# Moving the low parts of the later weights from VectorE to GpSimd

## What was changed

GpSimd now makes the low part (`split_low`, line 474: `ring_l = raw - ring_h`, 128x768) of every weight from number `FIRST_BEHIND = U2 + 3 = 7` on: the last five shared units and all 80 ring units. It does so in a program of its own, in the order of the numbers, each as soon as ScalarE's high part is there. VectorE keeps numbers 0 to 6 and no longer waits for them ahead of the passes. ScalarE, TensorE and the loads are unchanged.

```diff
+        FIRST_BEHIND = U2 + 3
@@ gpsimd, behind base_shifted
+            def one_pass(b, stream):
+
+                streamed = [s for s, (kind, _) in enumerate(stream) if kind != "shared"]
+                for q in range(len(streamed)):
+                    no, places, _ = ring_job(b, q, streamed)
+                    split_low(nc.gpsimd, no, places)
+
+            pool.wait_ge(weight_split, FIRST_BEHIND)
+            for no in range(FIRST_BEHIND, U2 + U3):
+                split_low(nc.gpsimd, no, lead_places(no))
+            with pool.Fori(0, B - 1) as b:
+                one_pass(b, STREAM)
+            one_pass(B - 1, LAST_STREAM)
@@ vector
-            FIRST_BEHIND, WEIGH_AT = U2 + 3, U3 - 2
+            WEIGH_AT = U3 - 2
@@
-            dve.wait_ge(weight_split, FIRST_BEHIND)
@@ vector, one_pass, behind unit_hidden
-                    if s + 2 in streamed:
-                        no, places, _ = ring_job(b, streamed.index(s + 2), streamed)
-                        split_low(dve, no, places)
@@
-                    if first and FIRST_BEHIND + s < U2 + U3:
-                        split_low(dve, FIRST_BEHIND + s, lead_places(FIRST_BEHIND + s))
```

## The program it belongs to

```python
x = x + L0(x)   # x @ (sum_g y_g * weight_g * mask) + bias
x = x + L1(x)   # x @ W_base + b_base + LoRA, weighted over 8 experts
# L2: one expert (argmax), hidden 512
up, gate = x @ wu + bu, x @ wg + bg
x = x + (silu(up) * gate) @ wd + bd
# L3: two of 8 experts (top-2 weights) and one shared MLP, hidden 1024 each
def mlp(x, g, u, d): return (gelu(x @ g) * (x @ u)) @ d
x = x + sum_e w_e * mlp(x, *skill[e]) + mlp(x, *shared)
```

## Where the time went without the edit

| | |
|---|---|
| median of the unprofiled runs | 496.63 us |
| the profiled execution, its time | 495.83 us |
| the profiled execution, its span | 494.1 us |
| TensorE matmul busy | 489.1 us (99%) |
| VectorE busy | 360.0 us (73%) |
| of it, low parts of ring weights (L474, 80 of them) | 76.1 us |
| ScalarE busy | 176.5 us (36%) |
| GpSimd busy | 2.1 us (0%) |
| TensorE clock granted | 1.00 in every stretch |

### Its profile

One profiled execution on the slowest core, in us unless ns is written; L12 is line 12 of the kernel. 1 busy time (PEld: TensorE's weight loads), 2 busy tenths in 40 slices (PEclk: granted clock), 3 DMA queues, 4 the chain that ended last, 5 costly groups with the idle time before them and its releaser, 6 DMA issues.

```text
span 494.1 us, 6573 instructions
## 1 busy us (share of the span) xinstructions
PE 489.1 (99%) x2202; PEld 404.6 (82%) x2202; DVE 360.0 (73%) x584; ACT 176.5 (36%) x272; POOL 2.1 (0%) x8
## 2 busy tenths in 40 slices
PE   8999999999999999999999999999999999999997
PEld 7788887888888888888888888888888888888886
DVE  4887998658675879775868678867676764666664
ACT  5745233235342333333443323332534122333330
POOL 0010000000000000000000000000000000000000
PEclk9999999999999999999999999999999999999999
DMA  8832411611322102332323110252132200130001
GB/s 300 361 110 85 160 70 21 198 64 64 129 68 102 43 0 69 92 117 74 117 86 105 42 42 20 59 168 94 64 102 89 95 13 1 64 122 6 0 1 43
DMA packets 17011, 42.74 MB, mean 87 GB/s; under 512 B 8673, under 2 KB 8929, under 8 KB 16993
## 3 DMA queue, kind: packets, MB, share of 16 engines
q1 hardware_dynamic: 15120, 38.58, 22.9%
q10 hardware_dynamic: 1872, 3.93, 2.3%
HBM read 39.62 MB, written 2.10 MB: 84 GB/s over the span
## 4 chain that ended last, share of the span: by engine, by line
PE 95%; DVE 3%; DMA 1%; issue 0%; SPq 0%; ACT 0%; DVEq 0%
PE act_ps L220 10%; PE act_ps L222 10%; PE act_ps L221 10%; PE lin_ps L222 10%; PE lin_ps L221 10%; PE lin_ps L220 10%; PE out_ps L222 8%; PE out_ps L221 8%; PE out_ps L220 8%; PE aux_ps L222 2%; PE aux_ps L221 2%; PE aux_ps L220 2%; DMA w_raw<-w_dram 1%; PE aux_ps L423 1%; PE aux_ps L425 1%; PE aux_ps L428 1%
## 5 line engine op out<-in xcount | busy, mean ns | idle before, releaser
L499 ACT ACTIVATE act_out<-act_ps 128x512 f32<-128x512 f32 x96 | 57.4, 598 | 246.1 <-PE act_ps L222 238.7
L559 DVE SCALAR_TENSOR_TENSOR hid_f<-act_out,cur_mix,lin_ps 128x512 f32<-128x512 f32 x64 | 47.8, 746 | 68.7 <-PE lin_ps L222 68.7
L572 DVE TENSOR_TENSOR hid_l<-hid_f,hid_h 128x512 fp32r<-128x512 f32 x112 | 77.5, 692 | 3.9
L474 DVE TENSOR_TENSOR ring_l<-raw,ring_h 128x768 fp32r<-128x768 f32 x80 | 76.1, 951 | 0.1
L468 ACT ACTIVATE ring_h<-raw 128x768 fp32r<-128x768 f32 x80 | 66.9, 838 | 0.0
L570 DVE CAST hid_h<-hid_f 128x512 fp32r<-128x512 f32 x112 | 47.9, 427 | 5.0 <-DVE hid_f L556 0.7
L220 PE MATMUL act_ps<-x_h,ring_h 128*128 128x512 f32 x128 | 50.0, 390 | 0.4 <-DVE ring_l L474 0.4
L222 PE MATMUL act_ps<-x_l,ring_h 128*128 128x512 f32 x128 | 49.8, 389 | 0.0
L221 PE MATMUL act_ps<-x_h,ring_l 128*128 128x512 f32 x128 | 49.8, 389 | 0.0
L220 PE MATMUL lin_ps<-x_h,ring_h 128*128 128x512 f32 x128 | 49.8, 389 | 0.0
L221 PE MATMUL lin_ps<-x_h,ring_l 128*128 128x512 f32 x128 | 49.8, 389 | 0.0
(11 more groups left out here) (191 smaller groups left out, 822.0 us busy)
## 6 DMA issues: line engine op xcount, KB each, us to landing
raw<-w_dram SPq DMA_DIRECT2D x44, 768.0 KB, 4.3
w_raw<-w_dram SPq DMA_DIRECT2D x4, 512.0 KB, 6.1
out_dram<-out_sb ACTq DMA_DIRECT2D x7, 256.0 KB, 2.0
x_f<-x_dram ACTq DMA_DIRECT2D x3, 512.0 KB, 4.0
w_t<-w_blocks SPq DMA_DIRECT2D x48, 16.0 KB, 1.8
x_f<-x_dram SPq DMA_DIRECT2D x2, 256.0 KB, 7.5
const_sb<-consts_dram SPq DMA_DIRECT2D x1, 258.0 KB, 5.7
out_sb<-consts_dram ACTq DMA_DIRECT2D x1, 256.0 KB, 2.8
```

What stands on the lines that cost most here:

```text
L474: eng.tensor_tensor(l, src, h.bitcast(F32), ALU.subtract).then_inc(weight_split, 1)
L499: nc.scalar.activation(act_out[:, par, :], act_ps[par][:, :], ACT.Gelu_apprx_tanh).then_inc(act_done, 1)
L559: ins = nc.vector.scalar_tensor_tensor(out=hid_f[:, par, :], in0=act_out[:, par, :], scalar=cur_mix[:, e:e + 1], in1=lin_ps[par][:, :], op ...
L572: nc.vector.tensor_tensor(hid_l[:, buf, :], hid_f[:, par, :], hid_h[:, buf, :].bitcast(F32), ALU.subtract).then_inc(hid_split, 1)
```

## Timing with the edit

Change in run time: +0.5%.

The changed kernel took 499.11 us (median of six runs, 497.97 to 499.56), the kernel before 496.69 us on the same chip (495.86 to 497.34): a ratio of 1.005, with a 95% interval of 1.004 to 1.006. That is 2.4 us slower, where 496.3 us was forecast. The profiled executions took 499.16 us (span 497.4) and 495.83 us (span 494.1).

What follows compares the result with a forecast made beforehand. TensorE was taken to bound the kernel, busy for 489.1 of 494.1 us. From 496.6 us, minus 0.4 for its one wait for VectorE, plus 0.1 for possible delay, came 496.3 us, range 495.5 to 497.5.

Steps and rivals of the forecast that it cites:

- VectorE's busy time is off the path: Whole trace: taking 85 low parts, about 81 us, from VectorE wins no more than TensorE's one wait for it, 0.4 us.
- VectorE's own work should lengthen a little: Ring units: SBUF interference lengthens VectorE's work a little, against 0.95 us given up per unit; hidden tile wanted two units later.
- a low part of GpSimd could come too late for TensorE: Steady stream: the new cost would be a late low part; 2.7 us fits 5.3 us latency and 4.07 us pace.
- the 2.7 us of the estimate: GpSimd's low part of 768 columns: six times its shorter 128-column call of 0.45 us, counting the fixed part six times.
- the other case: Ring units: low parts of 6.2 us exceed TensorE's 4.07 us, losing some 2.1 us on most of 80; near 650 us.
- The 6.2 us: GpSimd's low part of 768 columns if it goes by the longer 128-column call: six times 1.03 us.
- right where VectorE makes the x of the third layer ready: GpSimd's five shared low parts run from about 35 us on; a delay there could cost some tenths, eating the gain.
- The milder case: Only the start of the third layer is held up: about 498 us; slower by over 0.2% overall had chance 0.13.
- The gain: First pass: TensorE's one wait for VectorE, for a low part of a ring weight, goes: about 0.4 us.
- All 85 low parts: Count of low parts taken from VectorE, 0.95 us each, about 81 us in all.

## Looking back

### Why the prediction was wrong

Main cause: each GpSimd low part holds off, for up to its full 1.85 us, the VectorE instructions that read two inputs from SBUF or are SBUF copies and casts. VectorE's mean cast grew from 427 to 1005 ns, and in the first pass, where VectorE had no idle time, this made TensorE late by 2.35 us. With GpSimd's instruction cut to 8 of 768 columns and everything else kept, but for two memsets at the start, the casts took 427 ns and the kernel 497.04 us against 496.82.

The Trainium skill, "SBUF — State Buffer", section "SBUF: two separate sides", calls the pair of ports that VectorE shares with GpSimd "an **exclusive lock**, not a bandwidth split": whichever starts first holds it for the whole instruction, and the VectorE instructions concerned are those in a 2-port mode and those with two SBUF inputs. The traces agree: a cast ended 0.28 us and an `xf_l`, which subtracts two SBUF tiles, 0.55 us behind GpSimd's end, and the `hid_f` products with one input in PSUM kept their mean of 745 ns.

Point by point:

- "VectorE's busy time is off the path": this step failed. It was read from averages, 73% busy and one wait of 0.4 us. The rows of the kernel before for the stretch in question say otherwise (us, then busy time and count of PE, PEld, DVE, ACT, POOL, the granted clock, the DMA share and GB/s):

```profile
41.50:50.00 8.50, 8.50 (x39) 7.02 (x39) 8.33 (x13) 3.21 (x5) 0.00 (x0) 1.00 0.28 98
50.00:70.00 20.00, 20.00 (x90) 16.57 (x89) 19.25 (x40) 6.23 (x10) 0.00 (x0) 1.00 0.31 103
70.00:82.00 12.00, 11.63 (x52) 9.28 (x51) 11.72 (x18) 3.49 (x6) 0.00 (x0) 1.00 0.24 75
```

  VectorE worked for 39.30 of these 40.5 us; it waited for no other engine there. Within them, at 75.90 us, stands the transpose that opens the moves of the next batch's W0, whose product had 1.25 us of slack: before the change its last input was ready that long ahead of the matmul. An engine without idle time whose deadline is 1.25 us away is next to the path.
- "VectorE's own work should lengthen a little": mis-sized. It gave up 77.0 us and got 85.5 us back. The prediction set 0.95 us given up per unit against nothing measurable; the cast alone got back 0.9 us (a median of 1328 ns with GpSimd at work in the three later passes alone).
- That a low part of GpSimd could come too late for TensorE, and would not: judged rightly. GpSimd took 1.85 us for 768 columns, below the 2.7 us of the estimate, and TensorE never waited for it. So the other case, 6.2 us each and a kernel near 650 us, was far off. The 6.2 us came from the longer of GpSimd's two calls for 128 columns in the kernel before, and that call already showed the collision:

```profile
33.09 0.95 DVE L474 TENSOR_TENSOR shared_l<-raw,shared_h 128x768 fp32r<-128x768 f32 x1
33.33 1.45 POOL L932 TENSOR_TENSOR const_sb<-const_sb,ident 128x128 f32<-128x128 f32 x2 [31.98 <-DVE hid_l L572]
```

  The first of the two calls, 1.03 us, began while VectorE made a low part from two SBUF inputs and ended 0.32 us behind it; the second, behind it, took 0.45.
- The five shared low parts "right where VectorE makes the x of the third layer ready", to cost "some tenths" and put into the sum at 0.1 us: the place was near, the size too small, the tile another. They ran from 39.35 to 49.88 us, behind that x (ready at 38.4), stretched `hid_l` to 2.21, `w_f` to 2.32 and a cast to 1.37 us, and cost 1.10 us in the trace. With these five alone on GpSimd the trace showed the same 1.10 us, and the median was 1.8 us above that of before. The milder case that the prediction named, the start of the third layer held up and about 498 us, was this one in part, and it was given too little weight.
- The gain: the 0.4 us wait did go. Without the collisions TensorE would have gained 0.69 us, by the trace of the kernel with 8 columns; no median shows it.
- All 85 low parts: a miscount, 81 moved. It doesn't change the sum.

The sum, from the traces of before and after, from the first hidden unit (21 us) on: 1.10 us for the five shared low parts, 0.19 us net from 52 to 81 us (the old wait gone, a new one of 0.6 us for `hid_f` in its place) and 1.06 us for the block moves make 2.35 us, against 2.42 us between the medians. For the last two the prediction had nothing beyond the gain of 0.4.

The later passes pay nothing. With GpSimd at work from the second pass on alone, casts took a median of 1328 ns there and the kernel 497.02 us against 496.82. VectorE has idle time there, which takes up the longer casts: over the whole changed kernel it waited 57.7 us ahead of the `hid_f` of the expert units (68.7 before).

### What to carry to other kernels

In these traces GpSimd's instructions left alone VectorE's instructions with an input in PSUM and its transpose, and held up those with two SBUF inputs and its SBUF copies, casts and tensor_scalars. So before work moves from VectorE to GpSimd, count the instructions of the second kind that VectorE keeps, and expect each to wait for the GpSimd instruction that it meets. Read VectorE's busy share in the stretch where it is fullest, together with the next deadline behind it, and not over the span. If GpSimd has to work beside a full VectorE, short instructions do less harm: three of 256 columns cost TensorE 0.3 us where one of 768 cost 2.35 (medians: 497.65 us against 496.82, and 499.11 against 496.69).

### What the runs showed of the hardware

- A GpSimd tensor_tensor (subtract, fp32 in, fp32r out) took 1.83 to 2.36 us for 128x768 (median 1.85), 0.73 for 128x256 undisturbed and 0.20 for 128x8; VectorE took 0.95 us for 128x768. The Trainium skill, "GPSIMD Engine Reference", section "Elementwise — side-by-side cycle accounting", has a measured ratio of 1.96 for 2048 columns; here it is 1.849 / 0.951 = 1.94.
- The wait doesn't depend on how short the VectorE instruction is: a copy of nine columns took 1.81 us in place of 0.17, and two `mix` instructions of four columns 1.87 us in place of 0.23.
- A GpSimd memset, which only writes, held VectorE too: a tensor_scalar of four columns in SBUF took 2.17 us in place of 0.17 and ended 0.02 us behind it.
- It works both ways: GpSimd's five low parts beside VectorE took 2.14 us each in the mean, where 1.83 is the shortest, and a 256-column piece 0.91 in place of 0.73.
- When both engines have instructions waiting, they alternate: in the kernel with three pieces in place of one, VectorE's cast got in behind the piece that was running, and the next piece ended later for it.
